# Wider score products and unread identity products on TensorE in two attentions that keep a maximum

## The edit

Two things are changed, both in `attention_phase`. The scores multiply the whole lane of 32 rows (`RW`) instead of `ROWS`, which was 26 in a1 and a2. As the line is shared and `ROWS` is gone, a0's scores go from 24 rows to 32 as well. The added rows hold zeros on the query side at least, so the scores are the same numbers.

And PE does extra products, `repeat`: three products of the identity with the mask tile repeated twice, 128 rows, 128 columns and 256 moving columns in bf16, into a bank that nobody reads before it is written again. They stand between `scores` and `prepare_top` of a head (`fill`): in a2 at head 12 of the steps b = 2 to 15, at heads 0 and 2 of the steps 3, 5, 7 and 9, and at heads 0, 2 and 4 of the steps 12 to 15; in a1 at heads 0, 2, 4 and 12 of the steps 12 to 15. Each waits for the semaphore of the last reader of its bank, `x` for M1 and `yT` for M0. No instruction of another engine is added or moved.

```diff
-    ROWS = KEYED + (2 if keep_max else 0)
...
-                        rows = slice(lane(h), lane(h) + ROWS)
+                        rows = slice(lane(h), lane(h) + RW)
...
+            def repeat(bank):
+                for _ in range(3):
+                    pe.matmul(bank[:, 0:N], lhsT=identb[:, :], rhs=trib[:, :].unsqueeze(1).broadcast_to([P, NT, P]),
+                              start=True, stop=True)
+
+            def fill(b, h):
+                if h in (0, 2) and (b % 2 and b <= LAST_UNIT or b > LAST_UNIT + 2) or h == 4 and b > LAST_UNIT + 2:
+                    pe.wait_ge(s["x"], b - 1)
+                    repeat(M1)
+                if h == 12:
+                    pe.wait_ge(s["yT"], b)
+                    repeat(M0)
...
                         if b or h >= EARLY:
                             scores(b, h // 2)
+                        if b >= (LAST_UNIT + 3 if causal else 2):
+                            fill(b, h)
                         if b + 1 < B:
                             prepare_top(b + 1, h // 2)
```

## The computation

```python
# a1
scores = jnp.einsum('bhtd,bhsd->bhts', q, k) * scale
scores = jnp.where(causal[None, None], scores, -jnp.inf)
weights = jax.nn.softmax(scores, axis=-1)
y = jnp.einsum('bhts,bhsd->bhtd', weights, v)
y = y.transpose(0, 2, 1, 3).reshape(B, T, C)
return y @ Wo + bo
# a2
q = _rmsnorm(q, wq)
k = _rmsnorm(k, wk)
attn = jax.nn.softmax(jnp.einsum('bqhd,bkhd->bhqk', qf, kf), axis=-1)
z = jnp.einsum('bhqk,bkhd->bqhd', attn, vf)
return z.reshape(b, s, d) @ Wo.T + bo
```

## Where the time went without the edit

| what | value |
|---|---|
| median of 3 runs | 2137.66 us (2134.94 to 2140.41) |
| span of the profiled execution | 2202.2 us, mean granted TensorE clock 0.892 |
| busy: PE, PEld | 1782.2 us (81%), 1220.6 us (55%) |
| busy: DVE, ACT, POOL | 1333.0 us (61%), 1106.6 us (50%), 1119.7 us (51%) |
| attention a1: first to last exponential | 1034.8 to 1320.1 us |
| attention a2: first to last exponential | 1576.5 to 1943.4 us |

### One profiled run, no edit

One profiled execution on the slowest core, in us unless ns is written; L12 is line 12 of the kernel. 1 busy time (PEld: TensorE's weight loads), 2 busy tenths in 40 slices (PEclk: granted clock), 3 DMA queues, 4 the chain that ended last, 5 costly groups with the idle time before them and its releaser, 6 DMA issues. The chain is left out here.

```text
span 2202.2 us, 42812 instructions
## 1 busy us (share of the span) xinstructions
PE 1782.2 (81%) x14502; PEld 1220.6 (55%) x14502; DVE 1333.0 (61%) x3904; ACT 1106.6 (50%) x2558; POOL 1119.7 (51%) x1939
## 2 busy tenths in 40 slices
PE   4989999796868888786999888889588888588884
PEld 3678888674433334343555447779234443257773
DVE  3478888745745555475888754334588887334344
ACT  2356666643536767453676454223256665352321
POOL 3156565533544555255667583532666655324365
PEclk9999999998988999897999888999578986569997
DMA  6581000000010000000000003555000000025554
GB/s 146 89 247 51 1 1 1 1 1 1 1 47 3 2 1 2 1 1 0 2 2 2 12 32 114 155 152 150 7 19 9 11 1 21 32 63 151 141 146 140
DMA packets 102401, 107.90 MB, mean 49 GB/s; under 512 B 14314, under 2 KB 81627, under 8 KB 101692
## 3 DMA queue, kind: packets, MB, share of 16 engines
q1 hardware_dynamic: 93548, 87.43, 15.2%
q0 software_dynamic: 8640, 17.74, 2.5%
HBM read 73.86 MB, written 36.44 MB: 50 GB/s over the span
## 5 line engine op out<-in xcount | busy, mean ns | idle before, releaser
L2131 ACT ACTIVATE a2prob<-PS 128x512 f32<-128x512 f32 x256 | 144.0, 597 | 116.3 <-PE PS L1876 94.8
L1626 DVE TENSOR_REDUCE a2mx<-PS 128x4 f32<-128x1024 f32 x128 | 155.8, 1219 | 53.2 <-PE PS L1852 34.7
L2131 ACT ACTIVATE a1prob<-PS 128x384 f32<-128x384 f32 x256 | 116.5, 491 | 73.6 <-PE PS L1876 72.4
L2134 ACT ACTIVATE a0prob<-PS 128x1024 f32<-128x1024 f32 x128 | 127.5, 1028 | 51.4 <-PE PS L1876 50.9
L1626 DVE TENSOR_REDUCE a1mx<-PS 128x6 f32<-128x768 f32 x128 | 121.6, 953 | 44.5 <-PE PS L1859 43.8
L1447 POOL TENSOR_SCALAR_AFFINE_SELECT a1prob<-a1prob 128x256 f32<-128x256 f32 x256 | 97.9, 411 | 65.3 <-ACT a1prob L2131 64.5
L2805 PE MATMUL PS<-m1bxT,m1bwr 128*128 128x256 f32 x360 | 91.4, 399 | 18.5 <-issue 9.2
L2659 POOL DMA_INDIRECT gy<-rows_out,pos x64 | 61.8, 965 | 84.7 <-DVE X L2725 27.9
L2805 PE MATMUL PS<-m1axT,m1awr 128*128 128x256 f32 x360 | 88.8, 391 | 14.7 <-ACT m1axT L2847 9.7
L2816 PE MATMUL PS<-k_W2e,m1bhid 128*128 x736 | 93.1, 281 | 8.6 <-DVE m1byo L2703 7.7
L82 PE MATMUL PS<-identb,parts 128*128 128x128 bf16 x1024 | 82.4, 230 | 16.9 <-DVE parts L1641 8.4
(11 more groups left out here) (539 smaller groups left out, 5164.9 us busy)
## 6 DMA issues: line engine op xcount, KB each, us to landing
m1awr<-expert_rows SPq DMA_DIRECT2D x45, 322.0 KB
m1bwr<-expert_rows SPq DMA_DIRECT2D x45, 322.0 KB
cv_im<-turned SPq DMA_DIRECT2D x48, 129.0 KB, 4.3
rows_in<-la_blank SPq DMA_DIRECT2D x46, 128.0 KB, 2.2
rows_out<-m1ayo SPq DMA_DIRECT2D x46, 128.0 KB
m1axin<-rows_in SPq DMA_DIRECT2D x43, 128.0 KB
rows_marked<-in_blank_rows SPq DMA_DIRECT2D x23, 130.0 KB, 2.7
m1bxin<-rows_marked SPq DMA_DIRECT2D x23, 130.0 KB
```

Source lines behind the costliest of these rows:

```text
L1626: v.tensor_reduce(mx[:, 2 * j:2 * j + 2, :], bank[:, :, 0:SEG * seg_len].rearrange("p h (s n) -> p h s n", n=seg_len), AX.X, ALU.max).then ...
L2131: act.activation(prob[:, h % RING, 0:n_prob], SB[(b * NH + h) % NSB][:, 0:n_prob], ACT.Exp, scale=scale).then_inc(s["exp"], 1)
L2134: act.activation(prob[:, h % RING:h % RING + EXPS, :], PS[:, h % NSB:h % NSB + EXPS, :], ACT.Exp, scale=scale).then_inc(s["exp"], EXPS)
```

## Timing with the edit

The kernel now needs 1.0% less time.

The changed kernel takes 2111.91 us (median of 4 runs, 2109.18 to 2118.24). The kernel before took 2136.3 us beside it (4 runs, 2132.83 to 2140.41). The ratio is 0.9895 with a 95% interval of 0.9865 to 0.9926: by it 22.4 us faster, with 15.8 to 28.8 as the bounds. The forecast was 2106 in a range of 2088 to 2140; its gain of 32 us is a little over the upper bound.

What follows compares the result with a forecast made beforehand. TensorE's granted clock was taken as the bound: quiet stretches of PE bring half clock, at which all wait for PE. Gains of 8 + 22.0 + 5.0 less 3 give 32.0 us, from 2137.7 to 2106 us, range 2088 to 2140.

Steps and rivals of the forecast that it cites:

- the terms for steps 12 and 13 of a2: Late steps of a2, each taken as 24.5 us: full clock would save 4 us in step 12, 6.5 in step 13.
- its steps 3, 5 and 7: Odd steps of a2: losing their slow-clock stretches would save 3.3 us in step 5, 9.9 in all three.
- Rivals 2 and 3: Rival 2, chance 0.10: clock unchanged, costs alone, 2141 us. Rival 3, 0.10: late steps stay at half clock, 2152 us.
- Rival 1: Only part of the clock returns, slow stretches reappearing at other heads; half of each clock term left, 2123 us, chance 0.18.
- The price of a fill: Three extra products on PE: 0.134 us each, 0.40 us a fill at full clock.
- the term for all fills: Cost of all 50 fills in a1 and a2 at full clock, mostly hidden: 3 us, between 0 and 20.
- a price for half clock: A fill on PE at half clock costs 0.80 us.
- The last steps of a2 and behind: Steps 12 to 15 of a2 and the stretch after: full clock saves 22.0 us, ends 0 and 28.
- The last steps of a1: Steps 13 and 15 of a1 and the stretch behind: full clock saves 5.0 us, POOL limiting, ends 0 and 8.
- The odd steps of a2: Steps 3, 5, 7 and 9 of a2: slow-clock stretches go, saving 8 us, ends 0 and 11.3.
- The wider rows: Scores at 32 rows in all attentions: cost taken as nothing, at most 1.5 us each; effect on the clock left open.

Runs made afterwards that it cites:

- early_only: Kernel before with the wider scores and only the extra products of steps 2 to 11 of a2: 2121.07 us, ratio 0.9922.
- rows_only: Kernel before with the scores widened to 32 rows and no extra products: 2129.37 us, ratio 0.995.
- before_again: The kernel before, unedited, profiled a second time: 2146.66 us in 1 run.
- root_only: Kernel before with the first part of the routing's root on POOL at head 2 instead of head 1: 2136.41 us, ratio 0.9996.
- late_fills_only: Kernel before with extra products in steps 12 to 15 of a1 and a2 alone, scores at 26 and 24 rows: 2124.44 us, ratio 0.9966.
- cover_head6: Changed kernel plus one fill behind the scores of head 6 in steps 3 to 9 (odd) of a2: 2112.93 us, 0.988 of the kernel before.
- fills_only: Changed kernel with all its extra products but the scores at 26 and 24 rows: 2120.07 us, 0.9928 of the kernel before.

## Looking back

### Why the prediction was right, and where its terms were off

**The direction held, and the mechanism in part.** In the last steps of a1 the fills bring the full clock and 4.6 us, and products of the same length on a small part of the array don't. In the last steps of a2 the clock is worth something in steps 14 and 15. But a part of the gain as large as that of the late fills, the one of the wider rows, was not forecast at all, and the terms for steps 12 and 13 of a2 and for its steps 3, 5 and 7 did not come. That the number came out near is in part luck. Rivals 2 and 3 are out: the mean clock is 0.924, and no late step is at half clock. Rival 1's picture, slow stretches that come back at another head, is what the odd steps show; the measured 2112 us lies between its 2123 and the forecast of 2106.

**The price of a fill** was set at 0.134 us a product from the turns of the earlier trace rows. The line of the extra products shows three in 0.50 us, and they start 0.43 us ahead of the next product (1661.33 to 1661.76 in the first of step 5), 0.11 to 0.12 apart after the first. The formula of the Trainium skill (TensorE: Matmul & The Clock Gate, Back-to-back issue gap), columns over 2.4 plus 2.5 ns, gives an estimate of 109 ns for 256 columns and was the nearer of the two. At full clock the term for all fills, 3 us, was right in kind: step 4 takes 17.20 us with its fill and 17.30 without. Where the clock stayed low a step with fills was up to 2.3 us longer (step 7: 26.00 at 0.80 in `early_only`, 23.7 at 0.78 in `rows_only`). The prediction gave a price for half clock, but its sum has no term for it.

**The last steps of a2 and behind: 22.0 forecast.** Here the size was off. Four profiles without stalls have no late fills (`before_again`, `root_only`, `rows_only`, `early_only`) and 77.8, 72.9, 74.2 and 69.0 us for steps 12 to 15, 73.5 in the mean. The eight with full-size late fills have 68.2 to 74.8, 70.6 in the mean. That is 2.9 us. From the end of a2 to the end of the program it is 231.3 against 227.8, 3.5 more.

The step of the working that failed is the one that took step 12 for 24.5 us and step 13 "for one like step 12". The first profile had a stall in step 12 as well, 3.06 us on ACT. In those four profiles step 12 takes 18.8 to 19.1 us, at clocks of 0.82 to 0.91, and with fills 19.3 to 21.3; step 13 takes 19.6 in the mean without them and 20.4 with them. So these two steps, 10.5 us of the forecast, gave nothing. Step 14 went from 19.7 to 18.0 in the mean, where 3.1 were forecast, and step 15 from 15.2 to 12.0, where 5.9 were; from half clock to full it is the 16.90 to 12.00 that the prediction worked out nearly (11), but step 15 finds the full clock without fills in some executions.

**The last steps of a1: 5.0 forecast.** 68.4 us without late fills (the same four), 63.8 with: 4.6. This term was right, with POOL busy for 56.05 of 63.60 as the bound that the prediction named.

Timed, all late fills together, in both attentions, are worth 7.3 us without the rows (`late_fills_only`, 0.4 to 14.3), where the prediction had 27.0 for them.

**The odd steps of a2: 8 forecast.** Step 9 came as forecast: 1.4 us by the prediction, and 21.30 to 19.50 measured. Steps 3, 5 and 7, the other 9.9 us at the upper end, were wrong at one step of the working: "step 5 at full clock would be 17.80 + 2.1 = 19.9". The 2.1 was read in a1, whose POOL has no norms of q and k in its list. In a2 the same routing work stands in POOL's list ahead of q and k, and a step at full clock takes 23.20 us (`cover_head6`). It isn't the amount of POOL's work: POOL is busy for 15.32 of 23.20 us in step 5 of a2 and for 15.25 of 18.10 in step 7 of a1. It is the order: DVE waits 2.64 us for q and k in steps 3, 5 and 7 of the kernel before, and this wait the prediction didn't follow. In step 9 it is 0.54. All fills of the steps 2 to 11 together show 258.0 us for a2's first twelve steps (the five profiles that have them at full size, `fills_only` among them) against 260.1 in six profiles without them, within the spread of either.

**The wider rows: nothing forecast.** The prediction said that no row of before tells whether they bear on the clock; then the ends of the range should have had a gain in them. Timed, they are 0.995 alone (0.9909 to 0.9991), and the late fills are 0.989 with and 0.9966 without them. In the nine profiles with 32 rows a1's first twelve steps, where no kernel has a fill, take 216.5 to 223.0 us, 219.6 in the mean; in the five with 26 rows, the first of the kernel before among them, 216.9 to 227.7, 222.6 in the mean. The two groups overlap widely. So that the rows act through the clock is a guess, and how they act stays open.

Put together, the means of the profiles give 2.9 + 3.5 + 4.6 + 2.1 + 3.0 = 16.1 us, at the lower end of the measured 15.8 to 28.8. They settle no more than the order of size: the stretch ahead of a1, which has no fill, takes 1033.5 to 1042.3 us in the fourteen profiles. The forecast came out near since the term that was missing, the rows, stood in for part of those that were too large.

### What to carry to other kernels

A slow stretch of the clock is worth only what the engine behind it would not have waited anyway: before pricing it, find a step of the same kind at full clock, or follow the wait that comes next (here DVE's for POOL), since a step of another attention has another list. And where the profiled execution stands 3% above the timed ones, profile the kernel a second time before taking a base from it: 10.5 of the 32 us here came from two steps with stalls, and nothing came of them.

### What the runs showed of the hardware that I had not expected

- Where the slow stretches fall changes from one execution to the next. The same kernel was timed between 2121.41 and 2153.65 us, and in two profiles of it a1's first twelve steps took 216.9 us at 0.96 once and 227.7 at 0.89 once.
- The last step of a2 took 16.9 us at 0.50, 15.1 at 0.68 or 11.8 to 12.1 at 1.00, and one with no extra product in it or in the three steps ahead (`early_only`) took the fastest course.
- DVE's wait for POOL in steps 3, 5 and 7 of a2 is 2.64 to 2.66 us in all ten profiles with POOL's and DVE's lists as before, at mean clocks of the step from 0.68 to 1.00, and 1.45 to 1.47 in the three with the root's first part later.
- Extra products on 32 rows and 32 columns took as long as those on 128 and 128 (268 and 273 ns), and left the clock of a1's last steps at 0.84 where the full-size ones had 1.00; in a2's last two steps it was at 1.00 with either.
